# First operand moved into place by TensorE, W0 loaded ahead, and the last two groups of a chunk given to VectorE

## What was changed

The first four of tile 0's seven operand blocks are no longer loaded: VectorE builds a row of shifted unit matrices from two copies of a unit matrix, TensorE multiplies the left factor by them into four PSUM banks, and VectorE reads the product's factor from there. `w0a` is issued on SyncE's queue behind the left factor, `w0b` on ScalarE's. TensorE gets one filler matmul ahead of tile 0's norm sum and three behind it. The left factor of every tile is loaded by three transfers with a semaphore of their own; a few places in tile 0 come later. In the last tile's last odd chunk VectorE multiplies and adds the last two groups (seven fields), and GpSimd's sum of the others is added to that.

```diff
-FIRST_Z0_DVE_AT = {24: 0, 28: 1, 32: 2, 36: 3}
+FIRST_Z0_DVE_AT = {30: 0, 34: 1, 38: 2, 42: 3}
+FIRST_LAYER0_AT = [12, 13, 14, 15, 16, 17, 19]
+FIRST_LEFT_AT = 4
...
+        def load_left(sp, i):
+
+            for r in range(PER_K):
+                sp.dma_start(xa[i % 2][r * FIELDS:(r + 1) * FIELDS, :],
+                             bass.AP(x2.tensor, i * ROWS, [[NROWS, FIELDS], [1, ROWS]])).then_inc(xa_loaded[i % 2], 16)
...
         @block.sync
         def _(sp):
+            for n in range(2):
+                sp.dma_start(eye2[0:FIELDS, n * FIELDS:(n + 1) * FIELDS],
+                             eye[0:FIELDS, 0:FIELDS]).then_inc(eye2_loaded, 16)
+            load_left(sp, 0)
+            load_w0(sp, w0a, w0s, 0)
             load_first(sp)
...
+        def shift_bank(j):
+
+            return inner[DVE][j] if j < EVEN_SLOTS else inner[POOL][j - EVEN_SLOTS]
...
             def left0(i):
-                wait_x0(act, i + 1)
+                wait_left(act, i + 1)
...
+            act.wait_ge(w0t_zeroed, 1)
+            load_w0(act, w0b, w0t, 1)
...
-            act.wait_ge(bias_loaded, 48)
             round_weights(0, 0)
+            act.wait_ge(bias_loaded, 48)
             square0(0, 0)
...
-                    multiply(i, n)
+                    if not (last and n >= PAIRS * GROUPS - LAST_GROUPS):
+                        multiply(i, n)
...
+            def first_product(j):
+                p = K0_PARTS[j]
+                if j < FIRST_SPLIT:
+                    dve.wait_ge(shifted, j + 1)
+                    source = shift_bank(j)
+                else:
+                    dve.wait_ge(first_loaded, X0_DMAS)
+                    source = x0[0][:, j, :]
+                nc.vector.tensor_tensor(x0[0][0:p, j, :], source[0:p, :], xa[0][0:p, :], ALU.mult
+                                        ).then_inc(z0_ready[DVE], 1)
+
+            dve.wait_ge(eye2_loaded, 32)
+            nc.vector.tensor_copy(shift[0:FIELDS, :, :],
+                                  bass.AP(eye2[:].tensor, 0, [[2 * FIELDS, FIELDS], [1, FIRST_SPLIT * PER_K], [1, FIELDS]])
+                                  ).then_inc(shift_ready, 1)
+            wait_left(dve, 0)
+            first_product(0)
             dve.wait_ge(w0_loaded, 2 * PER_K * 16)
...
-            for j in range(K0):
-                if j in (0, FIRST_SPLIT):
-                    dve.wait_ge(first_loaded[j // FIRST_SPLIT], PER_K * 16)
-                product0(nc.vector, DVE, 0, j, xa[0])
+            for j in range(1, K0):
+                first_product(j)
...
+            def finish_odd_chunk(i):
...
+                    if m < first + 2:
+                        dve.wait_ge(total_ready[DVE], (i + 1) * PAIRS)
+                        ins = nc.vector.tensor_scalar(sum_, source, scalar, None, ALU.mult)
+                    else:
+                        dve.wait_ge(macs, done + m - first - 1)
+                        ins = nc.vector.scalar_tensor_tensor(sum_, source, scalar, sum_, ALU.mult, ALU.add)
+                    ins.then_inc(macs, 1)
+                dve.wait_ge(macs, done + FIELDS - first)
+                nc.vector.tensor_tensor(part[:, 0, :], part[:, 0, :], part[:, 1, :], ALU.add).then_inc(macs, 1)
+                dve.wait_ge(macs, done + FIELDS - first + 1)
+                dve.wait_ge(fold_ready, 1)
+                nc.vector.tensor_tensor(total[POOL][:], total[POOL][:], part[:, 0, :], ALU.add
+                                        ).then_inc(total_ready[POOL], 1)
...
+            def shift_fields(j):
+                rows = shift[0:FIELDS, j * PER_K:(j + 1) * PER_K, :].rearrange("k r h -> k (r h)")
+                nc.tensor.matmul(shift_bank(j)[0:PER_K * FIELDS, :], rows, xa[0][0:FIELDS, :],
+                                 start=True, stop=True).then_inc(shifted, 1)
+
+            def keep_busy(n):
+                for _ in range(n):
+                    nc.tensor.matmul(acc12[:], w0s[0:PER_K * FIELDS, 0, :],
+                                     w0s[0:PER_K * FIELDS, 0:CHUNKS, :].rearrange("p j o -> p (j o)"),
+                                     start=True, stop=True)
+
             pe.wait_ge(ones_set, 1)
+            pe.wait_ge(shift_ready, 1)
+            wait_left(pe, 0)
+            for j in range(FIRST_SPLIT):
+                shift_fields(j)
             pe.wait_ge(w0_summed, 2)
             for j in range(K0):
                 layer0(0, j)
+            keep_busy(1)
             feature_sum(0, 0, 0)
+            keep_busy(3)
             tile(0, first=True)
```

More of the change, by code:

```diff
@@ L56 @@
 PAIRS = 4
+LAST_GROUPS = 2
 MACS = PAIRS * FIELDS
@@ L118, in cin @@
         identity = sb("identity", [128, 128])
+        eye2 = sb("eye2", [128, 2 * FIELDS])
+        shift = sb("shift", [128, FIRST_SPLIT * PER_K, FIELDS])
         xa = [sb(f"xa{b}", [128, ROWS]) for b in range(2)]
@@ L147, in cin @@
         PART_OF = [n for n, (a, b) in enumerate(PARTS) for _ in range(a, b)]
-        first_loaded = [sem("x0_loaded0_low"), sem("x0_loaded0_high")]
-        xa_loaded = sem("xa_loaded")
+        first_loaded = sem("x0_loaded0_high")
+        eye2_loaded = sem("eye2_loaded")
+        shift_ready = sem("shift_ready")
+        shifted = sem("shifted")
+        xa_loaded = [sem("xa_loaded_even"), sem("xa_loaded_odd")]
         x0_loaded = [sem("x0_loaded_even"), sem("x0_loaded_odd")]
@@ L167, in cin @@
         adds = sem("adds")
+        fold_ready = sem("fold_ready")
         total_ready = [sem("total_dve"), sem("total_pool")]
@@ L215, in macs_by, with load_w0 @@
             return mac_no(i, v, min((g + 1) * GROUP, FIELDS))
+        def load_left(sp, i):
+            for r in range(PER_K):
+                sp.dma_start(xa[i % 2][r * FIELDS:(r + 1) * FIELDS, :],
+                             bass.AP(x2.tensor, i * ROWS, [[NROWS, FIELDS], [1, ROWS]])).then_inc(xa_loaded[i % 2], 16)
         def load_first(sp):
+            a = FIRST_SPLIT
             for r in range(PER_K):
[L220 to L228, removed]
+                n = len(range(r, SHIFTS, PER_K)[a:])
+                sp.dma_start(x0[0][r * FIELDS:(r + 1) * FIELDS, a:a + n, :],
+                             bass.AP(x2.tensor, (r + PER_K * a) * NROWS,
+                                     [[NROWS, FIELDS], [PER_K * NROWS, n], [1, ROWS]])).then_inc(first_loaded, 16)
+        def load_w0(eng, w0x, t, first):
+            for r in range(PER_K):
+                a = first if r == 0 else 0
+                n = len(range(r, SHIFTS, PER_K))
+                eng.dma_start(t[r * FIELDS:(r + 1) * FIELDS, a:n, :],
+                              w0x[r + PER_K * a::PER_K].rearrange("j h o -> h j o")).then_inc(w0_loaded, 16)
         def load_x0(sp, i):
             b, col = i % 2, i * ROWS
-            sp.dma_start(xa[b][0:PER_K * FIELDS, :],
-                         bass.AP(x2.tensor, col, [[0, PER_K], [NROWS, FIELDS], [1, ROWS]])).then_inc(x0_loaded[b], 16)
+            load_left(sp, i)
             for r in range(PER_K):
@@ L239, in load_x0, with wait_left @@
                                      [[NROWS, FIELDS], [PER_K * NROWS, n], [1, ROWS]])).then_inc(x0_loaded[b], 16)
-        X0_DMAS = (1 + PER_K) * 16
+        X0_DMAS = PER_K * 16
+        def wait_left(eng, i):
+            eng.wait_ge(xa_loaded[i % 2], (i // 2 + 1) * X0_DMAS)
         def wait_x0(eng, i):
@@ L357, in product_pair, with merge @@
                 return products[:, slot:slot + 2, :].rearrange("p s c -> p (s c)")
-            def merge(i, v):
+            def merge(i, v, short=0):
                 pair = i * PAIRS + v
+                count = pair * ADDS + ADDS - short
                 h = ROWS // 2
-                pool.wait_ge(adds, pair * ADDS + ADDS - 2)
+                pool.wait_ge(adds, count - 2)
                 nc.gpsimd.tensor_tensor(wide[:, 0:ROWS], wide[:, 0:ROWS], wide[:, ROWS:], ALU.add).then_inc(adds, 1)
-                pool.wait_ge(adds, pair * ADDS + ADDS - 1)
+                pool.wait_ge(adds, count - 1)
                 nc.gpsimd.tensor_tensor(wide[:, 0:h], wide[:, 0:h], wide[:, h:ROWS], ALU.add).then_inc(adds, 1)
-                pool.wait_ge(adds, pair * ADDS + ADDS)
+                pool.wait_ge(adds, count)
                 wait(pool, turned, pair)
                 nc.gpsimd.tensor_tensor(total[POOL][:], wide[:, 0:UNITS], wide[:, UNITS:h], ALU.add
-                                        ).then_inc(total_ready[POOL], 1)
+                                        ).then_inc(fold_ready if short else total_ready[POOL], 1)
             def tile(i, last=False):
                 for v in range(PAIRS):
-                    for q in range(1, GROUPS // 2):
+                    short = LAST_GROUPS // 2 if last and v == PAIRS - 1 else 0
+                    for q in range(1, GROUPS // 2 - short):
                         add_pair(i, v, q)
                         if v == 0 and q in Z0_POOL_AT and not last:
+                            wait_left(pool, i + 1)
                             wait_x0(pool, i + 1)
```

(39 more changed lines are left out.)

## The computation

```python
prev = x
for k in range(3):
    z = einsum('bmd,bhd->bdmh', x, prev).reshape(b, D, m * h)
    t = einsum('bdc,co->bdo', z, ws[k]) + bs[k]      # 128 units
    t = transpose(t, (0, 2, 1))
    norm = sqrt(sum(t * t, axis=(-2, -1), keepdims=True))
    t = t / norm
    logit.append(t)
    prev = t
return sum(concatenate(logit, axis=1), axis=-1)
```

## Baseline

| | us |
|---|---|
| median of 3 runs (lowest to highest) | 2003.93 (2002.56 to 2004.72) |
| the profiled execution, its own time | 2004.24 |
| the profiled execution, its span | 2002.4 |
| TensorE matmul busy | 1962.2 (98%) |
| VectorE busy | 1723.0 (86%) |
| GpSimd busy | 1634.2 (82%) |
| ScalarE busy | 1542.4 (77%) |
| mean granted TensorE clock | 0.996 |

### Its profile

The page is one execution under the profiler, slowest core; times in us unless marked ns, Lnnn a source line. Parts: engine busy times, 40 slices in busy tenths (PEclk is TensorE's granted clock), DMA queues, the critical chain, the costliest instruction groups (busy, mean ns, idle before and its releaser), DMA issues. The chain is left out here.

```text
span 2002.4 us, 33992 instructions
## 1 busy us (share of the span) xinstructions
PE 1962.2 (98%) x8516; PEld 1556.3 (78%) x8516; DVE 1723.0 (86%) x5941; ACT 1542.4 (77%) x5293; POOL 1634.2 (82%) x999
## 2 busy tenths in 40 slices
PE   4999999999999999999999999999999999999997
PEld 3777787777887777877778877778877788777786
DVE  4988898888988888988889888889888898888897
ACT  3877787777887777877778877778777788777786
POOL 3888888888878888888888888888888888888887
PEclk9999999999999999999999999999999999999998
DMA  8210111110111101111101111011111011110000
GB/s 217 56 42 16 29 42 42 40 38 6 42 42 40 41 19 26 42 42 40 38 7 42 42 40 41 21 24 42 42 41 39 5 42 42 41 41 5 4 5 2
DMA packets 56975, 73.62 MB, mean 37 GB/s; under 512 B 16953, under 2 KB 26794, under 8 KB 56778
## 3 DMA queue, kind: packets, MB, share of 16 engines
q1 hardware_dynamic: 54603, 70.60, 15.2%
q10 hardware_dynamic: 2175, 0.85, 0.2%
HBM read 69.86 MB, written 1.57 MB: 36 GB/s over the span
## 5 line engine op out<-in xcount | busy, mean ns | idle before, releaser
L443 ACT ACTIVATE products<-inner,xrow 128x128 f32<-128x128 f32 x4992 | 1421.5, 371 | 401.5 <-PE inner L765 396.8
L635 DVE SCALAR_TENSOR_TENSOR part<-inner,xrow,part 128x128 f32<-128x128 f32 x4608 | 1302.5, 345 | 179.0 <-PE inner L765 168.5
L763 PE MATMUL inner<-wh,ph 128*128 128x512 f32 (+1 forms) x2560 | 1090.4, 426 | 3.9 <-ACT ph L428 3.9
L353 POOL TENSOR_TENSOR wide<-wide,products 128x1024 f32<-128x1024 f32 (+1 forms) x384 | 886.2, 2308 | 196.4 <-ACT products L443 186.7
L764 PE MATMUL inner<-wl,ph 128*128 128x512 f32 (+1 forms) x2560 | 987.8, 386 | 0.0
L765 PE MATMUL inner<-wh,pl 128*128 128x512 f32 (+1 forms) x2560 | 987.8, 386 | 0.0
L763 PEld LDWEIGHTS inner<-wh,ph 128*128 128x128 f32 x2560 | 481.5, 188 | 144.8 <-DVE part L635 36.9
L764 PEld LDWEIGHTS inner<-wl,ph 128*128 128x128 f32 x2560 | 482.2, 188 | 133.5 <-issue 52.2
L765 PEld LDWEIGHTS inner<-wh,pl 128*128 128x128 f32 x2560 | 480.9, 188 | 93.2
L353 POOL TENSOR_TENSOR wide<-products 128x1024 f32<-128x1024 f32 x128 | 306.4, 2394 | 105.4 <-ACT products L443 105.2
L708 PE MATMUL acc<-x,w0s 117*128 117x512 f32 (+1 forms) x448 | 230.5, 597 | 21.4 <-DVE x L322 21.4
(11 more groups left out here) (38 smaller groups left out, 536.5 us busy)
## 6 DMA issues: line engine op xcount, KB each, us to landing
x<-x SPq DMA_DIRECT2D x62, 546.0 KB
x<-x SPq DMA_DIRECT2D x31, 468.0 KB
xa<-x SPq DMA_DIRECT2D x31, 234.0 KB
xrow<-xr SPq DMA_DIRECT2D x64, 78.0 KB, 2.0
ws<-w SPq DMA_DIRECT2D x8, 512.0 KB, 11.8
out<-outb SPq DMA_DIRECT2D x96, 16.0 KB, 1.4
x<-x SPq DMA_DIRECT2D x3, 312.0 KB
ws<-w SPq DMA_DIRECT2D x2, 448.0 KB, 15.2
```

The source lines that it names most:

```text
L353: nc.gpsimd.tensor_tensor(wide[:, 0:n], before, product_pair(v, q)[:, 0:n], ALU.add).then_inc(adds, 1)
L443: ins = nc.scalar.activation(products[:, n % PRODUCT_SLOTS, cols], inner[POOL][n % ODD_SLOTS][:, cols], ACT.Copy, scale=xrow[layer - 1][:, ...
L635: ins = nc.vector.scalar_tensor_tensor(to, source, scalar, sum_, ALU.mult, ALU.add)
L763: nc.tensor.matmul(to, ph[k][:, rows], high, start=True, stop=False)
```

## Measured

Run time went up by 1.1%.

The kernel takes 2024.83 us (median; 2024.52 to 2025.09) against 2003.56 us before: a ratio of 1.0106, 95% interval 1.0088 to 1.0123. It became 1.1% slower. The profiled execution has a span of 2022.7 us at a mean granted clock of 0.998.

What follows compares the result with a forecast made beforehand. It took TensorE to bound the middle, leaving only start and end to gain. The terms 9 + 2 + 1.5 + 2 - 1.5 gave 13 us, rounded up to 14: 1990 us, range 1986.5 to 1994.

Steps and rivals of the forecast that it cites:

- In the middle TensorE sets the time, so what the change can move is the start and the end.: Whole kernel: tiles follow without a gap in the middle, so only start and end can gain; 13 us, rounded to 14.
- The strongest way to a slower time: Tile 0: late second-layer weights and tile 1 operand, half-clock filler matmuls; 2009 us; slower by over 0.2% had 0.03.
- W0, the weights of layer 0, about 9 us sooner: Start: W0 behind only the 0.23 MB left factor, 0.94 MB not loaded; at about 9.5 us, 9 us sooner.
- Filler matmuls: Start, first inner sums: they should spare some of the half-speed stretch at granted clock 0.58; 1.5 us gained.
- waits in tile 0: Tile 0: weights and second tile's operand come at the same DMA rate but are needed some 12 us sooner; 1.5 us off.
- The end, with a pair fewer for GpSimd to add, 2 us: Last tile: without GpSimd's last pair (about 2.2 us) the fold is ready near 1992.2; a further add costs 0.2 us.
- nearly all of it at layer 0: Start: shift matmuls run while W0 is on its way, so TensorE reaches layer 0 with its clock up; 2 us gained.

## Afterwards

### Why the prediction was wrong

**The main cause.** The change put two small tiles (the unit matrices) into the middle of the layout of SBUF, the on-chip memory of the tiles. With that the weights (`wh`, `wl`), the moving operand of nearly all matmuls, which is streamed through TensorE, lay 2208 bytes further on, while the stationary operand (the rows `ph`, `pl`, loaded into TensorE ahead of each matmul) stayed. The two had stood a multiple of 256 bytes apart; now the remainder was 160. Each 512-column matmul then took 233.9 instead of 228.4 ns, from one start to the next. There are 6912 of them (three for each of 9 groups of four fields, 8 chunks in the two layers and 32 tiles), so 5.5 ns each would be 38 us. Some of it was not lost or was given back: beside a matmul of another kind they lost about 2 ns, and between the last 384-column matmul and the next 512-column one it went from 218 to 176 ns. With the two tiles declared behind all others, and nothing else altered, the kernel took 1994.23 us: the place of the tiles costs 30.6 us. In the kernel before, without any of the change, moving the stationary operands by 128 bytes (the tiles behind them by 256) cost 22 us (2025.52 us), and moving the weights by 128 bytes more took it back (2004.28 us).

**"In the middle TensorE sets the time, so what the change can move is the start and the end."** This is the step that failed. The first half was right, and it is just why the second was wrong: where TensorE sets the time of 1950 us, whatever changes its pace by 1% outweighs both ends. The prediction took the matmuls' durations for fixed and gave no reason; the diff does not touch them. It did not look at what the diff does to the tiles' addresses. The middle, put at no change, became 29.4 us longer, while the two ends became 9.1 us shorter.

**The strongest way to a slower time** was named as late loads and a hold-up of TensorE in tile 0, for 2009 us. That is not what happened: the 512-column distance was the same 234 ns in the first tile as in the last, and with the two new tiles put last the same loads and the same schedule gave 1994.23 us.

**W0, the weights of layer 0, about 9 us sooner.** Right: the sum of its halves starts at 10.32 us instead of 19.06.

**Filler matmuls (extra ones ahead of the first inner sums, to keep TensorE's clock up) 1.5 us, waits in tile 0 1.5 us against.** Nearly even, as put: the first inner sums ran at a granted clock of 1.00 instead of 0.58, and their first nine distances took 2.2 instead of 3.95 us, 1.8 us less. With the tiles put last the lead over the kernel before was 7.3 us at the first inner matmul and 8.1 us at the last, so 0.7 us net came of both. The longest wait of TensorE in tile 0, for GpSimd's total, was 2.0 us there instead of 0.7.

**The end, with a pair fewer for GpSimd to add, 2 us.** Right: 1.9 us. GpSimd's sum was ready 3.9 us behind the end of the last inner matmul instead of 6.1; VectorE's further add and the step to it took 0.4 us of that back, where 0.2 was put.

Without the misplaced operands the parts sum to 7.3 + 0.7 + 1.8 = 9.8 us, and the run with the tiles put last was 9.5 us faster than the kernel before. The prediction had 13 to 14 for this, so without the main cause too it would have been too high by 3 to 4 us, nearly all of it at layer 0.

### What to carry to other kernels

A new tile in SBUF is not free of effect even where it fits: it moves all tiles declared behind it. Where TensorE sets the time, declare new tiles last, or pad by an amount that puts the operands right again (either brought this kernel to 1994 us; 96 bytes of padding did, 32 did not), and compare the distance of an untouched matmul in the trace before and after; here it did 1.4% fewer in the same time, and that was worth more than the whole change (30.6 against 9.5 us). In a kernel like this one, keep the moving and the stationary operand of the float32r matmuls at the same remainder of 256 bytes.

### What the runs showed of the hardware

**The operands' places against each other set the pace of a matmul.** The offset is the moving operand's address less the stationary one's, as a remainder of 256 bytes; float32r is the type in which these operands are declared. At an offset of 0 (five kernels) a 512-column float32r matmul followed the last after 228.1 to 228.4 ns; at 32, 128, 160 and 192 bytes (five kernels in which both `wh` and `wl` were off) after 232.3 to 233.9 ns; other remainders were not tried. The same addresses of the weights gave 2024.94 us with `ph` and `pl` in place and 2002.94 us with these moved by the same 128 bytes. Odd and even multiples of 256 were alike. Matmuls of 384 columns did not suffer (those of `wl` with `ph`: 173 to 177 ns in all eleven kernels), nor did layer 0's in plain float32 (458 ns), in which both operands had moved together and never apart, so that nothing is shown for it. TensorE loads the next stationary operand while the moving one streams (28.34 to 28.53 us in the matmul of 28.26 to 28.73 us), and a clash of these two reads could be behind it; no run shows that, and why the matmul ahead of the moved operand loses too stays open.

The Trainium skill, in "TensorE: Matmul & The Clock Gate", section "Wait — 56ns, not 53.3ns?", gives 215.7 ns from start to start for 512 columns once the array is at its upper clock. These matmuls, each with a weight load of its own and in float32r, never came to that: a mean of 228.1 ns in the best of the kernels, 233.9 ns in the worst.

The Trainium skill's "SBUF — State Buffer", section "Operand start alignment", says which starts are legal and adds that this is about legality, not speed. The runs here add the speed: all these places are legal, and they differ by 2.4% in a matmul's distance.
